# Cross-attention and routed experts on one core: units placed from a table, three unit banks, one bank for both value accumulators

## The chip, the cores and the metric

One core of one Trainium2 chip runs the whole program. Its engines are TensorE (PE), VectorE (DVE), ScalarE (ACT), GpSimd (POOL) and SyncE (SP, which here only issues DMAs). The metric is the device time of one execution in microseconds; the kernel before has a median of 799.98 us over 3 runs (797.36 to 801.27). Lower is better.

## The reference

Eight batch items of 256 rows of width 256 go through a cross-attention block with a residual, and then through a mixture of experts with a residual. Cut to what matters:

```python
x = x + xattn(ctx_1024, layernorm(x), ...)   # 8 heads of 64, per batch item:
    xn, ln = layer_norm(ctx), layer_norm(latents)
    q = ln @ Wq                               # 256 x 512
    k = concat(rope(xn @ Wkv_k), ln @ Wkv_k)  # 512 keys
    v = concat(xn @ Wkv_v, ln @ Wkv_v)
    out = softmax(q k^T / 8) v @ Wo
x = x + ffn(layernorm(x), ...)                # 2048 rows, 8 experts of width 1024, top 2
    scores = xf @ Wr + br; weights = softmax over the 2 best
    out = sum over the 2: w * (gelu(xf @ W1[e] + b1[e]) @ W2[e] + b2[e])
```

## The kernel before, in words

The program has no scheduler: every engine runs a list written by hand, and semaphores alone order the engines. Products in fp16 are made of a high and a low half of each operand (three matmul groups), so nearly every tensor is written twice: ACT makes the high half, DVE or POOL the low half.

**Turns and steps.** The attention runs in eight turns, one batch item each. A turn has 19 steps (`LAST_STEP`). At every even step below 16 PE writes the scores of two (head, query tile) pairs to two of three banks `psS` (L1155); DVE takes the negative maximum (L893), ACT the exponential (L645); at steps 2 to 17 PE transposes the probabilities of two steps earlier into the one bank `psT` (L1164) and ACT copies them out (L641); at even steps from 4 on PE multiplies them with the values into an accumulator `psO` (L1177), one accumulator for a chunk of four pairs, two accumulators in turn.

**Units.** Between these steps stand units: everything else, in pieces that use one PSUM bank `proj` each, of which there are two in rotation. `fill` is PE's part, `evacuate` that of ACT and DVE. For the next batch item: TX, TC (transposed inputs, ACT L590 and L593, POOL splits them), Q0, Q1, L0, L1 (queries and latent keys; ACT writes the high half, then DVE the low half, L848), X0 to X3 (context keys with their rotation, DVE L853 to L856, then a cast on ACT), V0 to V3 (values; ACT copies V0, V2, V3 out at L606, DVE V1). For the present one: R0 to R3 bring the inverted row sums of a chunk into the layout of its accumulator (PE L1104, ACT L608), and DVE multiplies the accumulator by them (L864). For the one before: WO0 and WO1 (output projection), RX, RS, GT, GB, LS (router: transposed rows, scores, places of tokens with the experts, the b2 product, the lists). In the place unit GT, DVE runs a chain of some twenty small operations (`find_places`, L811 to L835).

**What sets the order.** A list gives each unit a whole step; at that step PE fills it behind the value product, ACT empties it behind the exponential, DVE behind the reduction (one row of a list, and the rule of the banks, are quoted below). An engine that waits for one entry of its list holds up all that follow in it.

```python
MID_AT = [("R3", 1), ("WO0", 2), ("WO1", 4), ("TX", 5), ("TC", 6), ("Q0", 7), ("R0", 7), ("Q1", 8), ("L0", 8), ("L1", 9),
...
    def bank(self, u):
        return self.index(u) % 2
```

**Around the turns.** A start makes turn 0's inputs. While the turns run, SP loads expert weights and ACT and DVE split them (L624, L775): two parts a turn, sixteen in the last turn. A tail finishes batch item 7 and the routing, and then 39 tiles of 128 routed rows go through the experts, which use `psS`, `psT`, `proj` and `psO` for themselves (`psH`, `psX`, `psY`).

Of the kernel before, what the change touches and what calls it, by code (L numbers as in the profile page):

```python
# [6 lines left out]
F16 = mybir.dt.float16  # L7
# [38 lines left out]
PROJ = ["TX", "TC", "Q0", "Q1", "L0", "L1", "X0", "X1", "X2", "X3", "V0", "V1", "V2", "V3"]  # L46
OUT = ["R3", "WO0", "WO1"]
RECIP = ["R0", "R1", "R2"]
ROUTE = ["RX", "RS", "GT", "GB"]
FIRST_AT = [("TX", 4), ("TC", 5), ("Q0", 6), ("R0", 7), ("Q1", 7), ("L0", 8), ("L1", 9), ("X0", 10), ("R1", 11), ("X1", 11),  # L50
            ("X2", 12), ("X3", 13), ("V0", 14), ("R2", 15), ("V1", 15), ("V2", 16), ("V3", 17)]
MID_AT = [("R3", 1), ("WO0", 2), ("WO1", 4), ("TX", 5), ("TC", 6), ("Q0", 7), ("R0", 7), ("Q1", 8), ("L0", 8), ("L1", 9),
          ("X0", 9), ("RX", 10), ("X1", 10), ("R1", 11), ("RS", 11), ("X2", 12), ("X3", 13), ("GT", 14), ("V0", 15),
          ("R2", 15), ("V1", 16), ("GB", 16), ("V2", 17), ("V3", 17)]
LS_AT = [MID_AT[0], MID_AT[1], ("LS", 3)] + MID_AT[2:]
LAST_AT = [("R3", 1), ("WO0", 2), ("LS", 3), ("WO1", 4), ("R0", 7), ("RX", 9), ("R1", 11), ("RS", 12), ("GT", 14), ("R2", 15), ("GB", 16)]
START_AT = [(u, 0) for u in PROJ]
TAIL_AT = [(u, 0) for u in OUT + ["LS"] + ROUTE + ["LZ"]]
SB = 3
PB = 3  # L60
LAST_STEP = STEPS + 3
# [9 lines left out]
class Turn:  # L71
# [10 lines left out]
    def bank(self, u):  # L82
        return self.index(u) % 2

    def before(self, u):

        return self.index(u) // 2
# [5 lines left out]
    def freed_before(self, bank, left=0):  # L93

        return (self.units_before + 1 - bank) // 2 - left

    def due(self, s):
        return [u for u in self.units if self.at[u] == s]


def turn_of(b):
    plans = [START_AT, FIRST_AT, MID_AT] + [LS_AT] * (B - 3) + [LAST_AT, TAIL_AT]
    return Turn(b, plans[b + 1], sum(len(plan) for plan in plans[:b + 1]), b < B - 1, b > 0)
# [21 lines left out]

def xlo_before(t):

    return 2 * (t.b + 1)
# [16 lines left out]
def splits_due(t, s):  # L145


    if not t.has_prev:
        return [(0, s // 3 - 1)] if s in (3, 6, 9, 12) else []
    if t.has_next:  # L150
        it, j = divmod(t.b - 1, 2)
        return [(1 + it, 2 * j + (s == 14))] if s in (5, 14) else []
    return [split for at, split in zip(LATE_STEPS, LATE_SPLITS) if at == s]
# [17 lines left out]
def build(nc, io):  # L171
    with ExitStack() as ctx:
# [144 lines left out]
        proj = [psum(f"proj{i}", [P, 512]) for i in range(2)]  # L317
        psS = [psum(f"psS{i}", [P, KEYS]) for i in range(SB)]
        psT = psum("psT", [P, KT, P])
        psO = [psum(f"psO{i}", [P, N]) for i in range(2)]  # L320

        psH = [[psS[0][:], psS[1][:]], [psS[2][:], psT[:].rearrange("p k q -> p (k q)")]]
        psY = [psO[0][:], psO[1][:]]
        psX32 = proj[tail_turn().bank("LZ")][:]
        psX = [t[:].bitcast(F16)[:, 0:2 * D] for t in proj]
# [26 lines left out]
        unit_freed = [sem(f"unit{i}_freed") for i in range(2)]  # L352
# [49 lines left out]
        def _(sp):  # L402
# [78 lines left out]
        def _(pool):  # L481
# [20 lines left out]
            def split_x(nth):  # L502

                for n, i in enumerate((1, 0)):
                    pool.drain()  # L505
                    pool.wait_ge(x32_ready, nth + n)
                    G.tensor_tensor(xT[:, 1, i], x32, xT[:, 0, i], ALU.subtract).then_inc(xlo_ready, 1)
# [19 lines left out]
            split_x(1)  # L527
            split_kx(0, 0)
            norm_in(2)
            split_x(3)  # L530
            split_kx(1, 1)
            for it in range((B - 2) // 2):
                for j in range(2):
                    t = mid_turn(it, j)
                    norm_in(2 * t.b + 1)
                    split_x(2 * t.b + 3)
                    norm_route(2 * t.b + 2)
                    split_kx(t.b + 1, 1 - t.parity)
# [30 lines left out]
        def _(act):  # L569
# [3 lines left out]
            def evacuate(t, u):  # L573
# [31 lines left out]
                elif u[0] == "V":  # L605
                    last = nc.scalar.activation(v[nxt][:, int(u[1]), :], bank[:], ACT.Copy, scale=1.0 / (SX * SW))  # L606
# [7 lines left out]
            def split_hi(e, n):  # L614
# [4 lines left out]
                else:  # L619
                    act.wait_ge(whole_loaded[e - (E - 3)], 32)  # L620
                if isinstance(e, int) and e >= E - 2:
                    act.wait_ge(whole_split, 4 * (e - (E - 3)))
# [7 lines left out]

            def turn(t):
                for s in range(LAST_STEP):
                    for e, n in splits_due(t, s):
                        split_hi(e, n)
                    if 2 <= s < STEPS + 2:
# [5 lines left out]
                        nc.scalar.activation(pT[:, j % 2, r], psT[:], ACT.Copy).then_inc(pt_ready, 1)  # L641
# [5 lines left out]

                    for u in [u for u in t.due(s - 1) if u[0] == "X"] + [u for u in t.due(s) if u[0] != "X"]:
                        evacuate(t, u)
                        if u == "RS":  # L650
                            exp_gap(t)

            act.sem_inc(exp_done, 2)
            act.sem_inc(pt_ready, 1)
# [9 lines left out]
            for u in PROJ:  # L664
                evacuate(start_turn(), u)
# [6 lines left out]
            act.wait_ge(pv_done, STEPS // 2 * (B - 1))  # L672
            for n in range(2):
                act.wait_ge(unit_freed[n], last_turn().freed_before(n))
# [48 lines left out]
        def _(dve):  # L723
# [55 lines left out]
            def choose(t):  # L779
# [5 lines left out]
                for q in range(QT):  # L785
# [3 lines left out]
                V.tensor_copy(idxf[:], idx[:, :, 0:TOPK])  # L789
                dve.wait_ge(egap_ready, t.b)  # L790
# [4 lines left out]
                V.tensor_tensor(pick[:], iota.unsqueeze(1).to_broadcast(flat),  # L795
                                idxf[:].rearrange("p q k -> p (q k)").unsqueeze(2).to_broadcast(flat), ALU.is_equal)
                dve.drain()
                V.tensor_tensor(w12[:, :, 1], egap[:], w12[:, :, 0], ALU.mult)
                picks = pick[:].rearrange("p (q k) e -> p q k e", k=TOPK)
                V.tensor_tensor(chosen[:], picks[:, :, 0, :], picks[:, :, 1, :], ALU.add)  # L800
# [36 lines left out]
            def evacuate(t, u):  # L837
                bank = proj[t.bank(u)]
                nxt = 1 - t.parity
                if u not in ("Q0", "Q1", "L0", "L1", "X0", "X1", "X2", "X3", "V1", "R0", "R1", "R2", "R3", "WO0", "WO1", "RS", "GT", "GB", "LS", "LZ"):  # L840
# [16 lines left out]
                elif u[0] == "V":  # L857
                    freed(t, u, V.tensor_scalar(v[nxt][:, int(u[1]), :], bank[:], 1.0 / (SX * SW), None, ALU.mult))
                elif u[0] == "R" and u[1].isdigit():
# [4 lines left out]
                    V.tensor_tensor(oT[:, c], psO[c % 2][:], oT[:, c], ALU.mult).then_inc(o_ready, 1)  # L864
# [12 lines left out]
                elif u == "GB":  # L877
                    tiles = x_all[:, bass.ds(QT * (t.b - 1), QT), :]
# [9 lines left out]

            def turn(t, nth_in, nth_route):
                for s in range(LAST_STEP):  # L890
                    if s < STEPS:
                        dve.wait_ge(s_filled, STEPS * t.b + s + 1)
                        V.tensor_reduce(negmax[:, s:s + 1], psS[s % SB][:], AX.X, ALU.max,  # L893
                                        negate=True).then_inc(negmax_ready, 1)
                    for e, n in splits_due(t, s):
                        split_lo(e, n)
                    if t.has_next and s == 2:
# [402 lines left out]
```

## Time and profile before

| | us |
|---|---|
| median of 3 runs | 799.98 |
| lowest, highest | 797.36, 801.27 |
| the profiled execution | 799.13 |
| its span, first to last instruction | 797.3 |
| PE, DVE, ACT, POOL busy in the span | 637.4, 481.3, 416.5, 149.7 |

The shares of busy time are means over stages with different limits, so the profile is read stage by stage: a turn begins at the first score matmul of its first pair (L1155), and the routing tail ends at the first transposition of gathered rows. In a timeline, the square bracket at a row's end is the idle time of that engine just before it and what ended it.

### The profile page before, as it was taken

The numbers are of one execution on the slowest core, as the hardware profiler recorded it, in microseconds if no ns is written. First come the engines' busy times: TensorE is split into PE (matmuls) and PEld (weight loads), VectorE is DVE, ScalarE is ACT, GpSimd is POOL, SyncE is SP. The second block draws the span as 40 slices with busy tenths as digits, with TensorE's granted clock in tenths as the row PEclk, the third lists the DMA queues.
The fourth block names the chain that finished last, engine by engine and source line by source line (L and its number), as shares of the span: only waits on it lengthen the run. The fifth ranks groups of instructions, "written<-read, shape, count | busy, mean of one in ns | idle before, by whom it ended". The sixth has DMA issues, their size and how long they took to land.

```text
span 797.3 us, 18293 instructions
## 1 busy us (share of the span) xinstructions
PE 637.4 (80%) x6327; PEld 489.8 (61%) x6328; DVE 481.3 (60%) x1171; ACT 416.5 (52%) x1028; POOL 149.7 (19%) x204
## 2 busy tenths in 40 slices
PE   1969878798698788788788786453999999999960
PEld 1547556366366456456456454343999999999950
DVE  4456467366566566566665668744766666666635
ACT  3376565365364374464465477401656555555536
POOL 2120121020020020021011000002333333333320
PEclk9999999799999999999999999665999999999995
DMA  8311010002001002002002072100111111111118
GB/s 287 121 32 49 1 64 5 0 2 67 2 1 67 1 1 68 1 2 67 1 1 67 28 258 73 53 14 28 40 46 53 39 53 46 46 53 41 51 34 316
DMA packets 28421, 43.39 MB, mean 54 GB/s; under 512 B 3832, under 2 KB 21056, under 8 KB 28352
## 3 DMA queue, kind: packets, MB, share of 16 engines
q1 hardware_dynamic: 23168, 31.69, 12.0%
q0 software_dynamic: 3840, 10.49, 4.1%
q8 instruction: 30, 0.49, 0.3%
q10 hardware_dynamic: 1360, 0.53, 0.2%
q14 instruction: 23, 0.19, 0.1%
HBM read 33.40 MB, written 9.44 MB: 54 GB/s over the span
## 4 chain that ended last, share of the span: by engine, by line
issue 57%; PE 27%; POOLq 9%; DMA 2%; ACT 2%; DVE 2%; DVEq 0%; SPq 0%; POOL 0%; ACTq 0%
PE psO L1230 13%; PE psS L1218 10%; PE psT L1218 3%; POOLq L512 3%; POOLq L488 2%; ACT weights L718 2%; POOLq L505 1%; PE proj L1206 1%; POOLq L518 1%; DMA yrows<-early,yids 1%; POOLq L491 1%; DMA tables<-in_tables 1%; DMA weights<-yrows 0%; POOLq L486 0%; DMA early<-xrows,wcol 0%
## 5 line engine op out<-in xcount | busy, mean ns | idle before, releaser
L1061 PE MATMUL proj<-weights 128*128 128x256 f16 (+1 forms) x960 | 149.3, 309 | 38.5 <-ACT early L606 10.2
L645 ACT ACTIVATE early<-psS,negmax 128x512 f32<-128x512 f32 x128 | 87.9, 687 | 119.0 <-DVE negmax L893 118.9
L1061 PEld LDWEIGHTS proj<-weights 128*128 128x128 f16 x960 | 93.3, 101 | 79.0 <-issue 15.8
L1230 PE MATMUL psO<-weights,early 128*128 x936 | 108.6, 273 | 0.4 <-DVE early L1030 0.4
L641 ACT ACTIVATE early<-psT 128x512 f32<-128x512 f32 x128 | 76.3, 596 | 60.4 <-PE psT L1164 58.1
L893 DVE TENSOR_REDUCE negmax<-psS 128x1 f32<-128x512 f32 x128 | 85.8, 680 | 34.7 <-PE psS L1155 34.7
L1164 PE MATMUL psT<-tables,early 128*128 128x128 f32 x512 | 82.6, 285 | 22.6 <-ACT early L641 22.6
L1230 PEld LDWEIGHTS psO<-weights,early 128*128 128x128 f16 x936 | 88.1, 98 | 11.3 <-issue 0.9
L1164 PEld LDWEIGHTS psT<-tables,early 128*128 128x128 f32 x512 | 57.6, 143 | 55.0 <-issue 46.8
L693 ACT ACTIVATE early<-psS,b1cur 128x128 f32<-128x128 f32 x236 | 67.2, 369 | 39.5 <-PE psS L1218 39.4
L1218 PE MATMUL psS<-early 128*128 128x128 f16 x1416 | 87.1, 221 | 0.0
L1218 PEld LDWEIGHTS psS<-early 128*128 128x128 f16 x1416 | 82.8, 99 | 2.3 <-issue 0.2
L1028 DVE TENSOR_SCALAR early<-early 128x512 f16<-128x512 f32 x78 | 34.3, 440 | 64.5 <-ACT early L693 59.4
L554 POOL DMA_INDIRECT yrows<-early,yids x39 | 39.7, 1017 | 130.8 <-ACT early L700 126.8
L1030 DVE SCALAR_TENSOR_TENSOR early<-early 128x512 f16<-128x512 f32 x78 | 54.0, 692 | 6.2 <-issue 0.5
L1003 DVE COPY early<-weights 128x4096 f16 x40 | 49.3, 1232 | 10.1 <-issue 10.1
L546 POOL DMA_INDIRECT early<-xrows,wcol x41 | 40.5, 989 | 38.1 <-DVEq L1018 21.4
L700 ACT ACTIVATE early<-psO 128x256 f32<-128x256 f32 x39 | 15.0, 384 | 49.1 <-PE psO L1230 49.1
L1109 PE MATMUL proj<-early 128*128 128x256 f32 x128 | 33.3, 407 | 6.0 <-DVE early L864 5.4
L1177 PE MATMUL psO<-early 128*64 128x128 f32 x512 | 36.8, 288 | 0.7 <-ACT early L641 0.7
L683 ACT ACTIVATE early<-proj 128x512 f16<-128x512 f16 x41 | 25.2, 616 | 20.5 <-PE proj L1206 20.5
L864 DVE TENSOR_TENSOR early<-psO,early 128x256 f32<-128x256 f32 x32 | 13.6, 425 | 35.8 <-ACT early L608 31.7
(158 smaller groups left out, 902.8 us busy)
## 6 DMA issues: line engine op xcount, KB each, us to landing
stage<-in_W SPq DMA_DIRECT2D x24, 512.0 KB, 4.0
weights<-in_W SPq DMA_DIRECT2D x4, 1024.0 KB, 6.8
weights<-yrows SPq DMA_DIRECT2D x8, 512.0 KB, 6.9
xrows<-xhl SPq DMA_DIRECT2D x8, 256.0 KB, 2.3
out<-x_all SPq DMA_DIRECT2D x8, 256.0 KB, 3.5
x_all<-in_x SPq DMA_DIRECT2D x1, 1792.0 KB, 10.3
weights<-in_ctx SPq DMA_DIRECT2D x1, 1792.0 KB, 14.8
weights<-in_Wkv SPq DMA_DIRECT2D x2, 512.0 KB, 6.4
```

The source lines that it names most:

```text
L546: G.indirect_dma_start(out=xg[w % 2], out_offset=None, in_=xrows, in_offset=bass.IndirectOffsetOnAxis(ap=xids[:, w:w + 1], axis=0)).then_i ...
L554: G.indirect_dma_start(out=yrows, out_offset=bass.IndirectOffsetOnAxis(ap=yids[:, w:w + 1], axis=0), in_=y[w % 2], in_offset=None).then_in ...
L641: nc.scalar.activation(pT[:, j % 2, r], psT[:], ACT.Copy).then_inc(pt_ready, 1)
L645: nc.scalar.activation(p[:, s % PB], psS[s % SB][:], ACT.Exp, bias=negmax[:, s:s + 1], accum_out=rowsum[:, t.parity, q, hh:hh + 1]).then_i ...
L693: last = nc.scalar.activation(h[i][:, c, :], psH[i][half][:, k * P:(k + 1) * P], ACT.Gelu_apprx_tanh, bias=b1cur[i][:, c:c + 1], scale=1.0 ...
L893: V.tensor_reduce(negmax[:, s:s + 1], psS[s % SB][:], AX.X, ALU.max, negate=True).then_inc(negmax_ready, 1)
L1003: V.tensor_copy(w1cur[i].rearrange("p s c f -> p (s c f)"), weights[:, bass.ds(e * WEXP, WEXP // 2)])
L1030: last = V.scalar_tensor_tensor(hs[i][:, 1, cs, :], h[i][:, cs, :], SH, hs[i][:, 0, cs, :], ALU.mult, ALU.subtract)
L1061: last = mm(out, left[:, a, c], right[:, b, c], start=(n == 0 and c == 0), stop=(n == 2 and c == KC - 1))
L1164: last = tr(psT[:, k, :], p[:, i % PB, k * P:(k + 1) * P], ident)
L1218: last = mm(psH[i][c // 4][:, c % 4 * P:(c % 4 + 1) * P], w1cur[i][:, ws, k, c * P:(c + 1) * P], xgT[i][:, xs, k, :], start=(n == 0 and k ...
L1230: last = mm(psY[i], hs[i][:, xs, c, :], weights[:, bass.ds(base + (ws * FC + c) * D, D)], start=(n == 0 and c == 0), stop=(n == 2 and c == ...
```

## The change

Each unit now has up to three places in quarter steps, one for PE, one for ACT and one for DVE, from a table; at each quarter an engine runs what the table puts there. The few rows below are of a middle turn; None means that this engine has no part in the unit.

```diff
+PLAN = {
...
+    "V3": (1.25, 2.25, None), "LS": (3.5, None, 3.0), "GB": (5.5, None, 5.25), "TX": (4.5, 5.25, None),
...
+    "L1": (10.0, 10.0, 10.25), "X0": (11.25, 13.0, 11.75), "X1": (12.5, 13.5, 12.75), "X2": (12.75, 13.75, 13.5),
+    "X3": (13.5, 16.5, 14.0), "V0": (15.5, 15.0, None), "V1": (16.0, None, 17.0), "R0": (6.25, 6.25, 6.75),
+    "R1": (10.5, 10.0, 12.0), "R2": (14.5, 14.25, 17.0), "RX": (10.5, 11.0, None), "RS": (11.75, None, 12.0),
+    "GT": (16.5, None, 18.75)}
...
+TASKS = {
+    "stats": 0.75, "xhat": 2.5, "route": 5.0, "xn": 8.25,
+    "gap": 12.0, "weigh": 16.0, "sums": 5.0}
...
+UB = 3
+TB = 1
+OB = 1
...
     def bank(self, u):
-        return self.index(u) % 2
+        return self.index(u) % UB
...
-        proj = [psum(f"proj{i}", [P, 512]) for i in range(2)]
+        proj = [psum(f"proj{i}", [P, 512]) for i in range(UB)]
...
-        psO = [psum(f"psO{i}", [P, N]) for i in range(2)]
...
+        psO = [psum(f"psO{i}", [P, N]) for i in range(2)] if OB == 2 else (lambda both: [both[:, i] for i in range(2)])(psum("psO", [P, 2, N]))
...
-                        if q == 0 and IC * t.b + c >= 2:
-                            pe.wait_ge(o_ready, IC * t.b + c - 1)
-                        pe.wait_ge(pt_ready, 1 + STEPS * t.b + 2 * j + 2)
+                        if q == 0 and IC * t.b + c >= OB:
+                            pe.wait_ge(o_ready, IC * t.b + c - OB + 1)
+                        pe.wait_ge(pt_ready, TB + STEPS * t.b + 2 * j + 2)
...
+                    if s < STEPS and s % 2 == 0:
+                        for i in (s, s + 1):
+                            dve.wait_ge(s_filled, STEPS * t.b + i + 1)
+                            V.tensor_reduce(negmax[:, i:i + 1], psS[i % SB][:], AX.X, ALU.max,
+                                            negate=True).then_inc(negmax_ready, 1)
...
             sp.wait_ge(pv_done, STEPS // 2 * (B - 1))
-            for n in range(2):
-                sp.wait_ge(unit_freed[n], last_turn().freed_before(n))
-            sp.wait_ge(kx_lo, IC * B)
             for i, e in enumerate((E - 3, E - 2)):
+                if e == E - 2:
+                    sp.wait_ge(unit_filled, last_turn().nth("V3"))
```

In words, besides: `psO` is one bank with two halves, and the value product of a chunk waits until DVE has multiplied the chunk before it (`o_ready`). V2 and V3 of a batch item are filled at the start of its own turn instead of at the end of the turn before. The b2 product GB of a batch item moves into the following turn; the tail gets one more, GY. DVE's reductions come two at a time, at even steps. The work behind the router scores is cut in two: `choose` ends with the chosen experts, and `weigh` (weights, gates) has a place of its own. At a turn's start PE waits only for L0, L1 and the context keys, and for V0 to V3 at the first value product. POOL does the router's norm between its two splits. The value accumulator of every second expert tile is the third unit bank, that of the others a half of `psO`. The last turn has the same table with a few later places (`LATE_PLAN`, `LATE_TASKS`), and its weight splits stand three quarters of a step later than before.

**Place 1: PE, end of turn 1 and start of turn 2** (`psS` scores, `psT` transpositions, `psO` value products, `proj` units; 128x512 are V units). Before:

```order
L1164 MATMUL psT<-tables,early 128x128 x4
L1177 MATMUL psO<-early 64x128 x8
L1061 MATMUL proj<-weights 128x512 x6
L1136 MATMUL proj<-b,gT 128x256 x2
L1164 MATMUL psT<-tables,early 128x128 x4
L1061 MATMUL proj<-weights 128x512 x12
L1177 MATMUL psO<-early 64x128 x8
L1155 MATMUL psS<-weights 128x512 x6
L1104 MATMUL proj<-tables,early 128x128 x2
L1155 MATMUL psS<-weights 128x512 x6
```

Now:

```order
L1128 MATMUL proj<-weights 128x512 x12
L1235 MATMUL psT<-tables,early 128x128 x4
L1191 MATMUL proj<-tables,g 8x128 x2
L1196 MATMUL proj<-chosen,square 128x8 x3
L1199 MATMUL proj<-chosen,square 128x8 x2
L1252 MATMUL psO<-early 64x128 x8
L1235 MATMUL psT<-tables,early 128x128 x4
L1252 MATMUL psO<-early 64x128 x8
L1224 MATMUL psS<-weights 128x512 x6
L1128 MATMUL proj<-weights 128x512 x12
L1171 MATMUL proj<-tables,early 128x128 x2
L1224 MATMUL psS<-weights 128x512 x6
```

V2 and V3 have moved from ahead of the last value product to between the first two score pairs of the next turn, and GT (L1191 to L1199) to ahead of the last two value products.

**Place 2: DVE, end of turn 2** (`negmax` is the reduction of scores; `psO,early` the multiplication of an accumulator; `rinv` and `rowsum` the inverted sums; `tables<-tables` is the last operation of GT's places). Before:

```order
L835 TENSOR_TENSOR tables<-tables 128x4
L893 TENSOR_REDUCE negmax<-psS 128x1
L864 TENSOR_TENSOR early<-psO,early 128x256
L858 TENSOR_SCALAR early<-proj 128x512
L879 TENSOR_TENSOR x_all<-proj,x_all 128x512
L884 RECIPROCAL rinv<-rowsum 128x4
L887 COPY early<-rinv 128x256
L893 TENSOR_REDUCE negmax<-psS 128x1 x2
```

Now:

```order
L972 TENSOR_REDUCE negmax<-psS 128x1 x2
L849 TENSOR_SCALAR den<-egap 128x2
L852 RECIPROCAL w<-den 128x2
L854 TENSOR_TENSOR w<-egap,w 128x2
L856 TENSOR_TENSOR gk<-pick,w 128x32
L857 COPY w_all<-w 128x4
L860 TENSOR_TENSOR g<-gk 128x16
L918 TENSOR_TENSOR early<-psO,early 128x256
L912 TENSOR_SCALAR early<-proj 128x512
L938 RECIPROCAL rinv<-rowsum 128x4
L941 COPY early<-rinv 128x256
L927 COPY gT<-proj 8x256
```

The chain of GT, which ended ahead of the turn's last reduction, now begins behind all of the turn's other work (L927) and runs up to the first two reductions of the next turn.

**Place 3: DVE, middle of turn 3** (`weights<-proj,weights` is the low half of Q0; `xn` and `xhl` the router's rows). Before:

```order
L893 TENSOR_REDUCE negmax<-psS 128x1 x2
L848 SCALAR_TENSOR_TENSOR weights<-proj,weights 128x512
L864 TENSOR_TENSOR early<-psO,early 128x256
L760 TENSOR_SCALAR xn<-x_all,rmv,rrstd 128x256 x2
L765 TENSOR_SCALAR xhl<-xn 128x2x256
L768 SCALAR_TENSOR_TENSOR xhl<-xn,xhl 128x256 x2
L893 TENSOR_REDUCE negmax<-psS 128x1
```

Now:

```order
L972 TENSOR_REDUCE negmax<-psS 128x1 x2
L902 SCALAR_TENSOR_TENSOR weights<-proj,weights 128x512
L918 TENSOR_TENSOR early<-psO,early 128x256
L808 TENSOR_SCALAR xn<-x_all,rmv,rrstd 128x256 x2
L813 TENSOR_SCALAR xhl<-xn 128x2x256
L816 SCALAR_TENSOR_TENSOR xhl<-xn,xhl 128x256 x2
L972 TENSOR_REDUCE negmax<-psS 128x1 x2
```

The order of these entries is kept: R0's multiplication (L918) stays behind the low half of Q0 and ahead of the router's rows; what is new is that the reductions around them are pairs, and that PE's value product of chunk 1 now waits for this multiplication.

## Rows read from the trace of the kernel before

**Rows 1.** Stages: us, busy us of each engine (instructions), granted clock, DMA share, GB/s.
```profile
38.44:90.34 51.90, 42.93 (x374) 28.86 (x374) 29.21 (x60) 33.50 (x73) 7.86 (x13) 0.97 0.10 31
90.34:154.96 64.62, 53.44 (x418) 35.37 (x417) 37.16 (x107) 32.33 (x73) 8.57 (x15) 0.92 0.07 22
154.96:216.31 61.35, 50.46 (x421) 34.41 (x421) 37.48 (x108) 32.33 (x73) 8.58 (x15) 0.97 0.07 23
216.31:277.65 61.34, 50.57 (x421) 34.50 (x421) 37.38 (x108) 32.33 (x73) 8.57 (x15) 0.97 0.07 22
...
461.75:517.36 55.61, 35.46 (x295) 24.32 (x293) 42.84 (x94) 37.42 (x71) 0.89 (x2) 0.89 0.42 138
517.36:550.73 33.37, 12.22 (x50) 9.31 (x50) 18.32 (x78) 0.80 (x2) 3.43 (x4) 0.60 0.04 12
```
**Rows 2.** Waits of PE in turn 3: us in total, times, longest.
```profile
PE proj L1061 <- ACT weights L606: 3.2, 1, 3.2
PE proj L1061 <- DVE weights L848: 2.1, 1, 2.1
PE psS L1155 <- ACT early L645: 1.8, 2, 1.3
PE psT L1164 <- ACT early L641: 1.6, 2, 0.8
PE proj L1119 <- DVE weights L856: 0.7, 1, 0.7
PE proj L1104 <- ACT weights L593: 0.7, 1, 0.7
PE proj L1104 <- DVE carry L817: 0.5, 1, 0.5
PE proj L1074 <- DVE weights L744: 0.2, 1, 0.2
```
**Rows 3.** Timeline of PE in turn 3: start us, us, line, operation, count, idle before.
```profile
236.56 1.09 PE L1177 MATMUL psO<-early 128*64 128x128 f32 x16
...
253.65 1.09 PE L1177 MATMUL psO<-early 128*64 128x128 f32 x16
...
262.51 1.46 PE L1061 MATMUL proj<-weights 128*128 128x512 f16 x6
...
265.27 1.09 PE L1177 MATMUL psO<-early 128*64 128x128 f32 x16
269.52 2.74 PE L1061 MATMUL proj<-weights 128*128 128x512 f16 x6 [3.16 <-ACT weights L606]
272.20 1.31 PE L1136 MATMUL proj<-b,gT 8*128 8x256 f32 x4
```
**Rows 4.** Timeline of DVE in turn 3 and the start of turn 4.
```profile
237.62 0.43 DVE L864 TENSOR_TENSOR early<-psO,early 128x256 f32<-128x256 f32 x1 [0.19 <-issue]
...
253.39 0.42 DVE L864 TENSOR_TENSOR early<-psO,early 128x256 f32<-128x256 f32 x1 [1.52 <-ACT early L608]
...
263.51 0.41 DVE L873 COPY gT<-proj 8x256 f32<-8x256 f32 x1
...
267.40 0.17 DVE L835 TENSOR_TENSOR tables<-tables 128x4 f32<-128x4 f32 x1
267.49 0.68 DVE L893 TENSOR_REDUCE negmax<-psS 128x1 f32<-128x512 f32 x1
269.87 0.42 DVE L864 TENSOR_TENSOR early<-psO,early 128x256 f32<-128x256 f32 x1 [1.70 <-ACT early L608]
...
278.50 1.29 DVE L893 TENSOR_REDUCE negmax<-psS 128x1 f32<-128x512 f32 x2 [3.81 <-PE psS L1155]
```
**Rows 5.** Timeline of ACT in turn 3.
```profile
268.20 0.69 ACT L645 ACTIVATE early<-psS,negmax 128x512 f32<-128x512 f32 x1 [4.50 <-DVE negmax L893]
268.79 0.19 ACT L645 ACTIVATION_READ_ACCUMULATOR early<-psS,negmax 128x1 f32 x1
...
269.62 0.61 ACT L641 ACTIVATE early<-psT 128x512 f32<-128x512 f32 x1
```

More of the change, by code:

```diff
@@ L46, with planned @@
 PROJ = ["TX", "TC", "Q0", "Q1", "L0", "L1", "X0", "X1", "X2", "X3", "V0", "V1", "V2", "V3"]
-OUT = ["R3", "WO0", "WO1"]
[L48 to L58, printed above, removed]
+PLAN = {
[7 rows of a table added]
+LATE_PLAN = dict(PLAN, **{
+    "RX": (9.5, 9.5, None), "RS": (12.25, None, 11.75), "GT": (17.5, None, 18.5)})
+TASKS = {
+    "stats": 0.75, "xhat": 2.5, "route": 5.0, "xn": 8.25,
+    "gap": 12.0, "weigh": 16.0, "sums": 5.0}
+LATE_TASKS = dict(TASKS, **{
+    "route": 5.75, "xn": 8.5, "gap": 14.5, "weigh": 14.5})
+SPLITS_AT = [1.75, 12.75]
+VALUES = ["V2", "V3"]
+NEXT = ["TX", "TC", "Q0", "Q1", "L0", "L1", "X0", "X1", "X2", "X3", "V0", "V1"]
+SUMS = ["R0", "R1", "R2"]
+OUT = ["R3", "WO0", "WO1"]
+ROUTE = ["RX", "RS", "GT"]
+LISTED = ["LS", "GB"]
+def planned(plan, *groups):
+    units = sum(groups, [])
+    return sorted(((u, plan[u][0]) for u in units), key=lambda unit: unit[1])
+START_AT = [(u, 0) for u in PROJ if u not in ("V2", "V3")]
+FIRST_AT = planned(PLAN, VALUES, NEXT, SUMS)
+SECOND_AT = planned(PLAN, VALUES, OUT, NEXT, SUMS, ROUTE)
+MID_AT = planned(PLAN, VALUES, LISTED, OUT, NEXT, SUMS, ROUTE)
+LAST_AT = planned(LATE_PLAN, VALUES, LISTED, OUT, SUMS, ROUTE)
+TAIL_AT = [(u, 0) for u in ("R3", "LS", "GB", "WO0", "WO1", "RX", "RS", "GT", "GY", "LZ")]
 SB = 3
 PB = 3
+UB = 3
+TB = 1
+OB = 1
 LAST_STEP = STEPS + 3
@@ L351, in build @@
         unit_filled = sem("unit_filled")
-        unit_freed = [sem(f"unit{i}_freed") for i in range(2)]
+        unit_freed = [sem(f"unit{i}_freed") for i in range(UB)]
         s_filled = sem("s_filled")
@@ L663, in _ @@
             act.wait_ge(gb_ready, 1)
-            for u in PROJ:
+            for u in start_turn().units:
                 evacuate(start_turn(), u)
@@ L887, in invert_sums, with planned_here @@
                 V.tensor_copy(oT[:, c].rearrange("p (q r d) -> p q r d", q=QT, r=2), sums).then_inc(rinv_ready, 1)
+            def planned_here(t, s, nth_in, nth_route):
+                tasks = t.tasks()
+                if t.has_next and s == tasks["stats"]:
+                    stats_in(t.b + 1)
+                if t.has_next and s == tasks["xhat"]:
+                    xhat_in(t.b + 1, nth_in)
+                for u in t.evacuated_at(s, 2):
+                    evacuate(t, u)
+                for c in range(IC):
+                    if s == tasks["sums"] + 4 * c:
+                        invert_sums(t, c)
+                if t.has_prev and s == tasks["route"]:
+                    dve.drain()
+                    for q in range(QT):
+                        stats_route(t.b - 1, q)
+                if t.has_prev and s == tasks["xn"]:
+                    xn_route(t.b - 1, nth_route)
+                if t.has_prev and s == tasks["weigh"]:
+                    weigh(t)
+                for e, n in splits_due(t, s):
+                    split_lo(e, n)
@@ L899, in turn @@
[L899 to L910 removed]
+                    planned_here(t, s, nth_in, nth_route)
@@ L1066, in fill @@
                 first = isinstance(t.b, int) and t.b == -1
-                if not (first and t.units.index(u) < 2):
+                if not (first and t.units.index(u) < UB):
                     pe.wait_ge(unit_freed[t.bank(u)], t.before(u))
```

166 lines of the change are left out of this document (90 added, 76 removed), and 2 rows, old and new, of the table PLAN.

## The prediction

> **What bounds the kernel now.** I read four views: the table by stage, the waits of TensorE in one turn, and the timelines of PE, DVE and ACT in that turn.
>
> The table [rows 1] cuts the 797.3 us at the first score matmul of each turn. Start 38.4 us; turn 0, 51.9; turn 1, 64.6; turns 2 to 6 from 154.96 to 461.75, 306.8 us or 61.36 each; the last turn up to the multiplication of R3, 55.6; routing tail 33.4; the rest is experts and output, which the change leaves as they are. In turn 3 PE is busy for 50.57 of 61.34 us, DVE for 37.4, ACT for 32.3: PE is the bound, and it stands still for 10.8 us. In the last turn it is DVE, 42.8 of 55.6 us against 35.5 on PE.
>
> The waits of turn 3 [rows 2] split those 10.8 us. The largest, 3.2 us, is unit V1 on the bank of V0. Its story is in the timelines: DVE runs the places of GT from 263.51 to 267.57 [rows 4], so the last reduction comes at 267.49, the last exponential at 268.20 after 4.50 us of idle ACT [rows 5], V0 is copied out only behind it, and V1 starts at 269.52 [rows 3]. It then takes 2.74 us where V0 took 1.46, and GB behind it 1.31 us: the granted clock of the turn is 0.97 [rows 1], that is, after this idle stretch PE ran for a while at the lower of its two levels (1.2 instead of 2.4 GHz). V1 loses 1.28 us by that and GB, by the same ratio, 0.6. At the full level PE's work is 50.6 - 1.9 = **48.7 us a turn**.
>
> **The change, part by part.** The sum is made against the profiled execution: 799.13 us, 1.8 above its span and 0.9 below the median 799.98.
>
> *Places in a middle turn.* No PE work is added or removed; I take the waits of [rows 2] one by one through the new order.
> - V1 on V0 (3.2) and the lower level behind it (1.9): GT's places now stand at the very end of DVE's turn, behind R2, V1 and the last sums, and beside them PE has the last two value products and a transposition. No exponential waits for them, V0 has three banks to rotate over. Gone; what is late next is the first reduction of the next turn, behind the 4.06 us of places.
> - Scores on exponentials (1.8): 1.3 of it is the second pair at the turn's start. Now V2 and V3 (1.46 each) and R3 stand between the first two pairs, 3.3 us of cover. The first exponential must also wait for GT's places; I keep 0.5 for that.
> - The unit on DVE's lower half of Q0 (2.1): with a third bank the unit that needs this bank is one later. Gone, but the product of chunk 1 now waits for R0's multiplication, which stands just behind that lower half: 0.5 kept.
> - Transpositions on ACT's copies (1.6): psT is still one bank, and a copy still stands before each next transposition; units stand between most of them. I keep 0.8, half in the last two of the turn.
> - R0 on ACT's TX (0.7): still the bank of TX, 0.6 kept.
> - The rest (RS on X0, R2 on GT's carry, TC): 1.4; RS stands a pair later, GT comes after R2. 0.4 kept.
>
> Kept together 0.5 + 0.5 + 0.8 + 0.6 + 0.4 = 2.8, so a middle turn is 48.7 + 2.8 = **51.5 us**, 9.9 less. DVE is then busy for 37.4 of 51.5 us, 73%, and ACT 63%: not bounds, if their order is right. Five turns: 306.8 - 257.5 = **-49.3**. Turn 1 has the same work but for LS and GB, and its clock was 0.92; I give it the same 51.5: **-13.1**.
>
> *Start and turn 0.* V2 and V3 leave the start: two units of 1.46 us, 2.9, of which I take 2.4, as the transposition of b1 and its copy must still follow. In turn 0 they stand between the first pairs, where PE now waits (it is busy for 42.93 of 51.9 us), and take the place of the next batch's V2 and V3 at its end: of 9 us idle I take 3.6. Together **-6**.
>
> *Last turn.* All 16 weight splits stay on DVE and ACT, so DVE's 42.8 us stay; of its 12.8 us idle, the part behind GT's places (the final splits start late, because the last exponential does) goes. I take **-4**, between +3 (V2 and V3 are now work of this turn too, 1.46 us each on PE) and -8.
>
> *Added waits.* With one bank for both accumulators PE's value product of a chunk waits for DVE's multiplication of the chunk before; behind it on PE stand all units and the next scores. Worked out below as a rival; in the sum it is the 0.5 above. SP's second load of a whole expert now waits for V3 of the last turn; queued behind it are a row store and the last four part loads. V3 stands at place 1.25, while SP comes there only after two part loads that DVE frees at 2.75 and 3.75: nothing. ACT's wait for V3 before a split at 6.75: nothing, likewise. POOL does the routing norm between its two splits of x: X0, which needs the second, stands five steps later: nothing. If that cover were gone it would be below 1.2 us a turn. The b2 product moves into the next turn, the tail has one more (GB, GY): one vector addition, hidden behind the wait for WO0. The experts read one half bank and one whole bank in place of two: nothing.
>
> Sum: -49.3 - 13.1 - 6 - 4 = -72.4; 799.1 - 72.4 = **727 us**.
>
> **Row against rule.** The row: at 253.39 DVE multiplies chunk 1 out of one accumulator for 0.42 us, while PE starts chunk 2 in the other at 253.65 [rows 3, 4]. With one bank this overlap cannot be. The Trainium skill, Perfetto Trace Analysis, section Matmuls, says that independent matmul groups should rotate through different PSUM banks, so that the evacuation of one overlaps the next group; PSUM — Partial Sum Buffer, section on bank collisions, adds that two engines on one bank collide even at different columns. The trace agrees so far as it shows the overlap. By that rule the merged bank gives time back, and the third unit bank wins it; by the rows the first is the rival that follows.
>
> **Rivals.**
>
> *The shared bank stalls PE (0.17).* With the old places the multiplications of R0, R1, R2 would come too late: they end at 238.05, 253.81 and 270.29, and the next chunk's product starts at 236.56, 253.65 and 265.27 [rows 3, 4], so with 0.1 us for the signal 1.6 + 0.3 + 5.1 = 7.0 us a turn. The new table puts R1 behind X0's rotation and R2 behind the weighing, both still ahead of the product that needs them; what decides is whether DVE is there in time. At half that price, 3.5 us in each of turns 0 to 6, +24.5: **751 us** (up to 776 at the whole). For it: R0 hangs on ACT's Q0, which hangs on both transposed inputs. Against: DVE has 14 us free in a turn.
>
> *PE at its floor (0.13).* Only 0.8 us of waits remain in turns 1 to 6: 49.5 each, -12, and the last turn gives 8: **711 us**.
>
> *Paired reductions put the softmax in line (0.04), slower.* DVE now takes two reductions together and runs units ahead of them; if every pair and every transposition were exposed, PE would wait per pair for two reductions and an exponential, 1.29 + 0.69 + 0.19 = 2.2 us, and per transposition for a copy, 0.61 + 0.15 [rows 4, 5]: 8 x 2.2 + 16 x 0.76 = 29.6 us a turn, 78.3 us; six turns 470 against 371.4, with no gain elsewhere **897 us**. It decides from 12.7 us of such waits in a turn; now there are 3.4 [rows 2].
>
> *The change only moves the waits (0.02).* The 10.8 us come back at other places: about **797 us**.
>
> **How the numbers follow.** Forecast 0.64, its own range 716 to 739 (middle turns of 49.8 to 53.5). A measurement here tells about 0.5%, 4 us, from no change. Faster: 0.64 + 0.17 + 0.13 = 0.94; same 0.02; slower 0.04. The range takes in the floor and the shared bank at half price: 711 to 751; what lies outside is 0.06 of the last two rivals and the far half of the second.
>
> **What would show it.** Right: middle turns of 51 to 52 us in the table by stage, clock near 1.00, no wait of V1 above 0.5 us, the second score pair right behind R3, PE above 94% busy. A shared-bank stall would show as waits of the psO products on DVE's multiplication (R0 to R2). The floor would show as waits under 1 us a turn; the slower rival as scores waiting for ACT's exponentials at every pair. The forecast is wrong if a middle turn is above 54 us, or if the last turn grows because the value units and the shared bank delay the final splits.

## The result, and the profile after

The changed kernel takes 717.38 us (median of 4 runs, 716.52 to 718.44) beside 798.67 us for the kernel before in the same session: a ratio of 0.898, 95% interval 0.8949 to 0.9011. The profiled execution took 718.44 us with a span of 716.3. The forecast was 727 (711 to 751): the time lies inside the range, but two of its terms were far off, one of them with the wrong sign.

The table by stage, cut as in [rows 1] at the first score matmul of a turn (us, busy us of each engine with instructions, granted clock, DMA share, GB/s): turns 0 to 4.

```profile
34.71:80.96 46.25, 41.45 (x374) 28.18 (x375) 29.41 (x60) 33.03 (x72) 8.74 (x13) 1.00 0.11 35
80.96:129.09 48.13, 46.27 (x413) 33.09 (x412) 35.41 (x100) 32.00 (x73) 10.42 (x15) 1.00 0.09 29
129.09:177.88 48.79, 47.76 (x423) 34.00 (x421) 37.34 (x108) 32.10 (x73) 10.35 (x15) 1.00 0.09 29
177.88:227.12 49.24, 47.65 (x421) 34.02 (x420) 37.84 (x110) 32.08 (x73) 10.12 (x15) 1.00 0.09 28
227.12:276.53 49.41, 47.81 (x422) 34.02 (x421) 37.64 (x109) 32.10 (x73) 10.32 (x15) 1.00 0.08 28
```

The last turn up to R3's multiplication, and the routing tail:

```profile
374.66:438.29 63.63, 42.97 (x315) 28.01 (x313) 44.27 (x100) 38.42 (x73) 0.89 (x2) 0.82 0.36 121
438.29:471.22 32.93, 11.72 (x45) 8.69 (x46) 19.26 (x79) 0.80 (x2) 3.42 (x4) 0.60 0.04 12
```

Subtracting stage by stage from [rows 1]:

| stage | before | after | measured | predicted |
|---|---|---|---|---|
| start and turn 0 | 90.34 | 80.96 | -9.4 | -6 |
| turn 1 | 64.62 | 48.13 | -16.5 | -13.1 |
| turns 2 to 6 | 306.79 | 245.57 | -61.2 | -49.3 |
| last turn | 55.61 | 63.63 | **+8.0** | -4 |
| tail | 33.37 | 32.93 | -0.4 | 0 |

The stages give -79.5, experts and output 1.5 less, together the 81.0 us of the two spans. In turn 3 PE is now busy for 47.65 of 49.24 us (97%) at a granted clock of 1.00, where it was 50.57 of 61.34 at 0.97.

The waits of PE in turn 3, in place of the eight of [rows 2] (us, times, longest):

```profile
PE psO L1252 <- ACT early L694: 0.7, 1, 0.7
PE psT L1235 <- ACT early L694: 0.5, 1, 0.5
PE proj L1176 <- DVE early L918: 0.4, 1, 0.4
```

PE at the start of turn 3 (start us, us, line, operation, count):

```profile
177.88 0.82 PE L1224 MATMUL psS<-early 64*128 64x512 f16 x6
178.63 2.76 PE L1128 MATMUL proj<-weights 128*128 128x512 f16 x12
181.23 0.38 PE L1171 MATMUL proj<-tables,early 128*128 128x128 f32 x2
181.54 0.82 PE L1224 MATMUL psS<-early 64*128 64x512 f16 x6
```

DVE and then ACT at the same place:

```profile
179.31 0.17 DVE L889 TENSOR_TENSOR tables<-tables 128x4 f32<-128x4 f32 x1
179.39 1.28 DVE L972 TENSOR_REDUCE negmax<-psS 128x1 f32<-128x512 f32 x2
```
```profile
180.11 0.69 ACT L699 ACTIVATE early<-psS,negmax 128x512 f32<-128x512 f32 x1 [3.31 <-DVE negmax L972]
```

The places of GT still hold up the first reduction: they end at 179.48, 1.6 us after the turn began, and ACT stands idle for 3.31 us. But PE meanwhile runs V2 and V3 (2.76 us) and R3, and the second score pair starts at 181.54 with no wait. The 3.2 us of V1 and the lower level behind it [rows 2, 3] are gone.

In the last turn the waits of PE are of another kind:

```profile
PE psO L1252 <- DVE early L918: 9.1, 2, 5.2
PE proj L1145 <- DVE xnT L886: 4.7, 1, 4.7
PE psT L1235 <- ACT early L694: 3.3, 3, 2.2
PE proj L1181 <- DVE xn L808: 2.2, 1, 2.2
PE psS L1224 <- ACT early L699: 0.8, 2, 0.5
```

9.1 us are the value products of chunks 2 and 3, waiting for DVE to multiply the chunk before out of the shared bank. PE, then DVE:

```profile
410.04 1.98 PE L1252 MATMUL psO<-early 128*64 128x128 f32 x16 [3.94 <-DVE early L918]
...
425.46 1.98 PE L1252 MATMUL psO<-early 128*64 128x128 f32 x16 [5.19 <-DVE early L918]
```
```profile
404.63 1.23 DVE L823 SCALAR_TENSOR_TENSOR weights<-stage,weights 128x1024 f16<-128x1024 f32 x1 [1.19 <-ACT weights L670]
...
408.14 1.23 DVE L823 SCALAR_TENSOR_TENSOR weights<-stage,weights 128x1024 f16<-128x1024 f32 x1
409.56 0.42 DVE L918 TENSOR_TENSOR early<-psO,early 128x256 f32<-128x256 f32 x1 [0.19 <-issue]
...
423.57 1.23 DVE L823 SCALAR_TENSOR_TENSOR weights<-stage,weights 128x1024 f16<-128x1024 f32 x1 [1.20 <-ACT weights L670]
424.99 0.42 DVE L918 TENSOR_TENSOR early<-psO,early 128x256 f32<-128x256 f32 x1 [0.19 <-issue]
...
430.10 1.23 DVE L823 SCALAR_TENSOR_TENSOR weights<-stage,weights 128x1024 f16<-128x1024 f32 x1 [4.24 <-ACT weights L670]
```

Both multiplications stand behind weight splits of 1.23 us. Ahead of the first are also the choice of the experts (405.95 to 408.06) and a split that waited 1.19 us for ACT's half; the split just ahead of the second waited 1.20 us for it. After each of the two stalls the same sixteen matmuls take 1.98 us instead of 1.09, the lower of PE's two levels; the stage's clock is 0.82. The stall then runs round the engines, as ACT shows:

```profile
428.52 0.60 ACT L694 ACTIVATE early<-psT 128x512 f32<-128x512 f32 x1 [4.98 <-PE psT L1235]
429.02 2.00 ACT L670 ACTIVATE weights<-stage 128x1024 f16<-128x1024 f32 x2
435.08 1.06 ACT L670 ACTIVATE weights<-stage 128x1024 f16<-128x1024 f32 x1 [4.07 <-DMA stage<-in_W]
```

ACT waits 4.98 us for a transposition that comes late on PE; its half of the next split stands behind that copy, and DVE idles for 4.24 us until it has it. DVE has the most work of all engines in this turn, and loses time to a stall of PE that its own queue made. The 4.7 us at L1145 belong to the end of the turn: the lists (LS) wait for GT's places on DVE. At the end a split waits 4.07 us for its load, as the stage it goes to came free late; R3's multiplication, which ends the turn, stands behind it.

### The profile page after: what moved, and what is told of

It is laid out like the page before. It is cut to its first block, busy times and chain, and to the rows that moved or that the text cites. A ratio compares the mean times of both kernels' runs of the same rounds, so it can differ in the third digit from the quotient of the medians.

```text
span 716.3 us, 18314 instructions
## 1 busy us (share of the span) xinstructions
PE 618.0 (86%) x6327; PEld 487.1 (68%) x6328; DVE 483.6 (68%) x1171; ACT 414.8 (58%) x1028; POOL 160.7 (22%) x204
## 4 chain that ended last, share of the span: by engine, by line
issue 51%; PE 31%; POOLq 12%; DMA 3%; DVE 2%; ACT 2%; DVEq 0%; SPq 0%; POOL 0%; ACTq 0%
PE psS L1293 11%; PE psO L1305 7%; PE proj L1305 7%; POOLq L551 5%; PE psT L1293 4%; POOLq L527 2%; PE proj L1281 1%; ACT weights L766 1%; POOLq L544 1%; POOLq L557 1%; DMA weights<-yrows 1%; POOLq L535 1%; POOLq L530 1%; DMA yrows<-early,yids 1%; DMA tables<-in_tables 1%
## 5 line engine op out<-in xcount | busy, mean ns | idle before, releaser
L1128 PE MATMUL proj<-weights 128*128 128x256 f16 (+1 forms) x960 | 139.8, 298 | 4.9 <-POOL weights L546 4.9
L1128 PEld LDWEIGHTS proj<-weights 128*128 128x128 f16 x960 | 91.4, 99 | 44.4 <-issue 13.5
L972 DVE TENSOR_REDUCE negmax<-psS 128x1 f32<-128x512 f32 x128 | 81.9, 681 | 7.1 <-PE psS L1224 7.0
L1305 PE MATMUL psO<-weights,early 128*128 x480 | 55.7, 273 | 0.3 <-issue 0.2
L1305 PE MATMUL proj<-weights,early 128*128 x456 | 52.9, 273 | 0.0
L1305 PEld LDWEIGHTS psO<-weights,early 128*128 128x128 f16 x480 | 45.4, 98 | 5.8 <-issue 0.7
L1305 PEld LDWEIGHTS proj<-weights,early 128*128 128x128 f16 x456 | 42.9, 98 | 5.0
L1252 PEld LDWEIGHTS psO<-early 128*64 128x64 f32 x512 | 28.9, 143 | 17.1 <-DVE early L918 10.3
L823 DVE SCALAR_TENSOR_TENSOR weights<-stage,weights 128x1024 f16<-128x1024 f32 x24 | 29.4, 1225 | 14.9 <-ACT weights L670 13.7
```

The costliest lines, as they stand in the source:

```text
L972: V.tensor_reduce(negmax[:, i:i + 1], psS[i % SB][:], AX.X, ALU.max, negate=True).then_inc(negmax_ready, 1)
L1128: last = mm(out, left[:, a, c], right[:, b, c], start=(n == 0 and c == 0), stop=(n == 2 and c == KC - 1))
L1252: last = mm(psO[c % 2][r * HD:(r + 1) * HD, q * P:(q + 1) * P], v[t.parity][:, k, (2 * c + r) * HD:(2 * c + r + 1) * HD], pT[:, j % 2, r, ...
L1305: last = mm(psY[i], hs[i][:, xs, c, :], weights[:, bass.ds(base + (ws * FC + c) * D, D)], start=(n == 0 and c == 0), stop=(n == 2 and c == ...
```

## The experiments

Eight kernels ran, in two sessions of four. All ratios are to the kernel before in the same session; each edit is to the changed kernel, unless a base is named.

**Two unit banks (e1).** The table stays, the third unit bank goes, and the value accumulators have a bank each again.

```diff
-UB = 3
+UB = 2
-OB = 1
+OB = 2
```

> Table of places kept, but two unit banks and two accumulator banks as before the change. Theory A (the gain of the middle turns comes from the places, the third unit bank is spare, and the shared accumulator bank only hurts in the last turn): middle turns 49 to 50.5 us against 49.1, last turn about 55 us against 63.6, total 708 to 718. Theory B (the places work only with the third unit bank): units wait for banks again, at least the 2.1 us on the lower half of Q0 in each of six middle turns, so middle turns of 51.2 us or more and a total of 722 us or more even with a short last turn.

Measured: 774.28 us, ratio 0.9702 (0.9681 to 0.9724). Turns 2 to 6 take 58.3 us in the mean, 9.2 more than with three banks; the last turn takes 61.7, 1.9 less. So the table with the banks of before wins only 24 of the 81 us, and Theory B holds, with far more than the 2.1 us a turn that it gave as the least. The last turn, in which no accumulator is shared here, is still 6.1 us above the kernel before, so, though two unit banks cost time there too, the shared bank is hardly the whole of its growth. The waits of PE in its turn 3:

```profile
PE proj L1128 <- ACT weights L635: 2.2, 1, 2.2
PE proj L1176 <- ACT early L648: 1.7, 1, 1.7
PE proj L1176 <- DVE x_all L921: 1.5, 1, 1.5
PE proj L1141 <- ACT weights L635: 1.2, 1, 1.2
PE proj L1128 <- DVE weights L902: 0.9, 1, 0.9
PE psO L1252 <- ACT early L694: 0.7, 1, 0.7
PE proj L1171 <- DVE weights L910: 0.5, 1, 0.5
```

All but the psO line are units that wait for their bank's copies on ACT or DVE; none of those six lines is left with three banks. V0 and V1 are not among them; they run in one piece even with two banks:

```profile
245.95 2.75 PE L1128 MATMUL proj<-weights 128*128 128x512 f16 x12
```

**The wait without the sharing (e2).** As e1, two accumulators, but PE waits for the multiplication of the chunk before as if they shared a bank.

```diff
-                        if q == 0 and IC * t.b + c >= OB:
-                            pe.wait_ge(o_ready, IC * t.b + c - OB + 1)
+                        if q == 0 and IC * t.b + c >= 1:
+                            pe.wait_ge(o_ready, IC * t.b + c)
```

> As the kernel with two unit banks and two accumulator banks, but the value product of a chunk waits for the multiplication of the chunk before, as with one bank. Theory A (the wait is the price of the shared bank, and it is paid in the last turn alone): middle turns within 0.3 us of the run without this wait, last turn about 8 us longer, total about 8 us more than that run. Theory B (the wait costs in every turn): 1 us or more in each middle turn, total 14 us or more above. Theory C (the last turn grew for the later splits and the value units in it, not for this wait): total within 2 us of the run without the wait.

Measured: 779.74 us, ratio 0.9759 (0.9728 to 0.979), 5.5 us over e1. Turns 1 to 6 together are 347.9 against 345.0 us; the last turn is 65.8 against 61.7, and only there a value product waits for DVE (in turns 1 to 6 the one wait of the value products is 0.7 us, on ACT):

```profile
PE psO L1252 <- DVE early L918: 9.1, 2, 5.2
```

It is the line of the changed kernel's last turn to the digit. So most of the price of one bank for both accumulators falls in the last turn, some 4 us of 5.5 here, and the wait alone makes it, for in e2 no bank is shared. Theories B and C fall by their totals; Theory A names the right turn, but gave it 8 us and the middle turns at most 0.3 where 0.5 was measured, which no wait of a value product explains.

**GT early again (e3).** Three unit banks, the weighing and GT back ahead of the last scores.

```diff
-    "GT": (16.5, None, 18.75)}
+    "GT": (13.75, None, 14.25)}
...
-    "gap": 12.0, "weigh": 16.0, "sums": 5.0}
+    "gap": 12.0, "weigh": 13.0, "sums": 5.0}
```

> The changed kernel with the weighing at 13.0, GT on PE at 13.75 and its DVE chain at 14.25, ahead of the last pair of reductions, in turns 1 to 6. Theory A (the chain of GT ahead of the last reductions was what cost 3.2 us of idle PE and the lower clock behind it): PE waits 3 to 4 us in each of six turns, 52 to 54 us a turn, total 735 to 747. Theory B (the third bank and the earlier value units would cover it): under 1 us a turn, total 717 to 724.

Measured: 757.84 us, ratio 0.9489 (0.9465 to 0.9513), 40 us more than the changed kernel, and more than the 747 at which Theory A ended; turns 1 to 6 take 54.8 to 57.9 us, 42.2 us more together, 7.0 each. PE near the end of its turn 3:

```profile
231.04 0.38 PE L1191 MATMUL proj<-tables,g 128*8 128x128 f32 x2 [2.04 <-DVE g L860]
...
240.41 1.09 PE L1235 MATMUL psT<-tables,early 128*128 128x128 f32 x4 [3.13 <-ACT early L694]
241.43 1.98 PE L1252 MATMUL psO<-early 128*64 128x128 f32 x16
```

ACT ahead of it:

```profile
238.51 0.69 ACT L699 ACTIVATE early<-psS,negmax 128x512 f32<-128x512 f32 x1 [4.74 <-DVE negmax L972]
...
239.67 0.60 ACT L694 ACTIVATE early<-psT 128x512 f32<-128x512 f32 x1
```

A stall behind GT's places is back, but not at V1, which runs with V0 in one piece (234.53, 2.75 us): it has moved to a transposition, whose bank `psT` ACT copies out only behind the late exponential. The lower level follows it (1.98 us for 1.09; clock 0.91 to 0.97 in turns 1 to 6), and 2.04 us go to GT's own wait for the weights; this second wait is what Theory A left out. Bank and order are both needed for the short turn, each against waits of its own.

**Multiplications ahead of the splits (e4).** In the last turn alone R1 and R2 are multiplied earlier on DVE.

```diff
-    "RX": (9.5, 9.5, None), "RS": (12.25, None, 11.75), "GT": (17.5, None, 18.5)})
+    "RX": (9.5, 9.5, None), "RS": (12.25, None, 11.75), "GT": (17.5, None, 18.5),
+    "R1": (10.5, 10.0, 10.5), "R2": (14.5, 14.25, 14.5)})
```

> The changed kernel with the multiplications of R1 and R2 in the last turn at 10.5 and 14.5 on DVE, right behind the pair of reductions and ahead of the weight splits, instead of 12.0 and 17.0. Theory A (9.1 us of the last turn are PE waiting for these two multiplications, queued behind splits on DVE): the last turn falls from 63.6 to 54 to 57 us, total 708 to 711. Theory B (the last turn is bound by the splits and the stage loads behind them): the waits move to the splits, last turn 62 us or more, total 715 or more.

Measured: 711.98 us, ratio 0.892 (0.890 to 0.894). The last turn falls from 63.6 to 57.3 us, and no value product waits for DVE any more. The bank is still shared: what cost 6.4 us was the multiplication's place in DVE's queue. Both numbers lie just outside Theory A's bounds (57 and 711) and far from Theory B's.

**The spare bank for the transpositions (e5).** Two unit banks, as in e1, but the freed bank goes to `psT`, and the accumulators still share theirs.

```diff
-UB = 3
-TB = 1
+UB = 2
+TB = 2
```

> The changed kernel with two banks for the units and the freed bank given to the transposed probabilities (two banks for them); the value accumulators still share one. Theory: the units need the third bank, because a unit's bank is freed only by ACT's and DVE's copies that stand in their own queues; a second bank for the transpositions takes away at most the waits on ACT's copies, 0.5 us in the changed kernel's turn 3 and 2 us in a turn with two unit banks. Middle turns of 56 to 58 us, 762 to 775 us in all. Rival: any spare bank does, and the gain is of the rotation as a whole: middle turns of 49 to 51 us, 715 to 730 us.

Measured: 777.27 us, ratio 0.9764 (0.9732 to 0.9797); turns 2 to 6 take 58.2 us in the mean, e1's 58.3. Against the changed kernel this run moves one bank and nothing else: the bank is worth 9 us a turn with the units. With the transpositions it brings nothing that shows: the run nearest to it, e2, has one `psT` and the same wait of the value products, and a ratio of 0.9759. Time and turns end slightly above the theory's ranges (775 and 58); the rival is far off.

**V2 and V3 behind the second pair (e6).**

```diff
-    "R3": (1.25, 1.25, 1.0), "WO0": (2.75, None, 3.0), "WO1": (4.0, None, 4.75), "V2": (0.5, 1.25, None),
-    "V3": (1.25, 2.25, None), "LS": (3.5, None, 3.0), "GB": (5.5, None, 5.25), "TX": (4.5, 5.25, None),
+    "R3": (1.25, 1.25, 1.0), "WO0": (2.75, None, 3.0), "WO1": (4.0, None, 4.75), "V2": (2.25, 2.75, None),
+    "V3": (2.5, 3.75, None), "LS": (3.5, None, 3.0), "GB": (5.5, None, 5.25), "TX": (4.5, 5.25, None),
```

> The changed kernel with V2 and V3 of a turn moved from in front of the second score pair to behind it. Theory: they are the cover of the first exponentials. Without them PE has only R3 (0.4 us) between the first two pairs; the second pair then waits for an exponential as it did before the change, 1.3 us or up to 2, in each of turns 1 to 6, and part of it returns in turn 0 and the last one: middle turns of 50.5 to 51.5 us, 726 to 732 us in all. Rival: the first reductions and exponentials are early enough in any case, as nothing but the places of GT stands ahead of them: middle turns stay at 49.1 to 49.5, 716 to 719 us.

Measured: 746.27 us, ratio 0.9354 (0.9327 to 0.9381), 29 us more, twice the largest rise that the theory allowed. The waits of its turn 3 (52.4 us):

```profile
PE psS L1224 <- ACT early L699: 2.0, 1, 2.0
PE proj L1176 <- ACT early L648: 1.6, 1, 1.6
PE psO L1252 <- ACT early L694: 0.7, 1, 0.7
PE psT L1235 <- ACT early L694: 0.5, 1, 0.5
```

The 2.0 us on the first exponential are the expected ones. The theory left out that the value units still have to be emptied: WO0 and WO1 come behind them, and one now waits 1.6 us for ACT's copy. Turns 2, 4 and 6 also run at a clock of 0.97 and take 53.6 to 54.2 us. Over turns 2 to 6 that is 20.4 us, the last turn adds 4.7, start, turn 0 and turn 1 3.3.

**Single reductions (e7).**

```diff
-                    if s < STEPS and s % 2 == 0:
-                        for i in (s, s + 1):
+                    if s < STEPS:
+                        for i in (s,):
```

> The changed kernel with each reduction of the scores at its own step again in place of two together. Theory: the pairs are of little weight; the second exponential of a pair comes a step later, its transposition needs it only then, and PE is bound by its own work: middle turns of 49 to 50.5 us, 715 to 727 us in all. Rival, that the pairs carry the gain: the second reduction falls behind the units' copies on DVE, exponentials come late, and scores wait at each pair: middle turns of 53 us and more, over 740 us. A second rival, the slower case of the prediction in small: pairs hold up the softmax, and single ones are faster, 705 to 713 us.

Measured: 743.0 us, ratio 0.9324 (0.9301 to 0.9346), 26 us more. By the total the rival's bound is met, by its place it is not: middle turns are 50.9 us, 1.8 more (the theory allowed 50.5), with 2.5 us of transpositions waiting for ACT's copies. 12 us are the last turn's, 75.6 us:

```profile
PE psO L1252 <- DVE early L918: 10.0, 2, 6.8
PE psT L1235 <- ACT early L694: 10.0, 5, 3.1
```

The lines fit a chain in which a second reduction, queued behind splits, makes late first its exponential, then the transposition, then ACT's split and the next split on DVE; no run takes this chain apart. The rival of the prediction by which pairs hold up the softmax falls: in this table pairs are worth some 26 us.

**The end without the last splits (e8).** On e4: the last two splits go behind the tail's routing norm, R3's multiplication goes ahead of GT's places, and the output products ahead of LS and GB.

```diff
-TAIL_AT = [(u, 0) for u in ("R3", "LS", "GB", "WO0", "WO1", "RX", "RS", "GT", "GY", "LZ")]
+TAIL_AT = [(u, 0) for u in ("R3", "WO0", "WO1", "LS", "GB", "RX", "RS", "GT", "GY", "LZ")]
...
-    return [split for at, split in zip(LATE_STEPS, LATE_SPLITS) if at + 0.75 == s]
+    return [split for at, split in zip(LATE_STEPS, LATE_SPLITS[:14]) if at + 0.75 == s]
...
             turn(last_turn())
-            for u in tail_turn().units:
+            evacuate(tail_turn(), "R3")
+            for split in LATE_SPLITS[14:]:
+                split_hi(*split)
+            for u in tail_turn().units[1:]:
                 evacuate(tail_turn(), u)
...
+                if not t.has_next and s == 18.0:
+                    evacuate(tail_turn(), "R3")
...
-            evacuate(t, "R3")
-            evacuate(t, "LS")
-            evacuate(t, "GB")
...
             xn_route(t.b - 1, 2 * B)
+            evacuate(t, "LS")
+            evacuate(t, "GB")
+            for split in LATE_SPLITS[14:]:
+                split_lo(*split)
```

> The run with the multiplications ahead of the splits (711.98 us) and, in addition, the end of the last turn in another order: the last two splits, which wait for their loads, stand behind the routing norm of the tail, R3's multiplication stands ahead of GT's places, and the output products ahead of the sums LS and the b2 product. Theory: what is left of the long last turn is the end of DVE's queue: R3's product was ready at 423 us and its multiplication came at 431, behind the places of GT (4.1 us) and splits that wait for loads on the last two stages. The output products then start 6 to 7 us earlier, and the places run beside them: 704 to 707 us. Rival: the end is set by other work of the tail (the routing of the last batch on DVE, or the splits that now stand in it and the experts that need them), and the time only moves behind: 710 to 713 us.

Measured: 706.48 us, ratio 0.8862 (0.8843 to 0.8881), the fastest version. Its last turn and tail:

```profile
374.62:426.18 51.56, 41.53 (x307) 27.34 (x305) 38.35 (x80) 36.58 (x71) 0.90 (x2) 0.83 0.39 132
426.18:460.70 34.52, 12.11 (x53) 8.89 (x54) 25.18 (x100) 2.91 (x4) 3.42 (x4) 0.60 0.11 36
```

The last turn is 12.1 us shorter than the changed kernel's, the tail 1.6 longer. Part of this is where the stage ends: that is R3's multiplication, and GT's places and two splits now come behind it. Turn and tail together take 86.1 us, for 90.0 in e4, 96.6 in the changed kernel and 89.0 in the kernel before. PE starts the output products at 426.75, directly behind R3's multiplication and 4.9 us earlier than in e4 (the theory had 6 to 7); GT's places run beside them. The time lies in the theory's range.

## Why the prediction was right and wrong

**Middle turns: mechanism right, term mis-sized.** The forecast of 51.5 us was 48.7 of PE's work and 2.8 of kept waits; measured were 47.7 and 1.6. The work term was 1.0 us too long, and not for the clock: e1's turn 3 has a granted clock of 1.00, seven waits, and PE busy for 48.6. A part of it is that neighbouring groups of matmuls overlap in the timeline of PE by 4.4 us in turn 3 before, 4.9 in e1 and 5.6 now (estimates, from starts and lengths of the rows); no run isolates it. Of the five kept waits three did not come at all (the first pair, R0 with the product of chunk 1, R0 on the bank of TX). For transpositions on ACT's copies 0.8 was kept and 0.5 came. The other 0.7 is new: the last value product now waits for ACT's copy, as V2 and V3 no longer stand ahead of it. The rest was 0.4, as written, but by luck: it is the output product WO0 waiting for R3's multiplication, none of the three waits (RS, R2, TC) for which it was kept.

The steps behind it stand in the rows: no V1 wait, the second score pair right behind R3, clock 1.00, PE above 94%; the turn itself, 49.1 us, is below the 51 to 52 named. The story of V1 itself had a cause too many: its wait is gone in e1 with two banks and in e3 with GT early, and in the table's order V0 stands directly ahead of V1, so that with two banks or three they never share one. What the third bank takes away are the waits of other units (e1), and what GT's later places take away is a late exponential that would stall a transposition (e3); e6 shows that V2 and V3 are what hides GT's places. Undone one by one, bank, order of GT, cover and pairs cost 9.2, 7.0, 4.1 and 1.8 us in a middle turn, 22 together, while all changes of the table and the banks gained 12.3: the parts lean on each other, and no share of the gain belongs to one of them alone.

**Turn 1, start and turn 0: mis-sized the same way.** Turn 1 got the same 51.5 and took 48.1. Start and turn 0 gave 3.7 and 5.7 us, for 2.4 and 3.6 foreseen; no run takes these apart.

**Last turn: the sign was wrong.** The step that failed is the one among the added waits by which PE's value product of a chunk waits for DVE's multiplication of the chunk before, and which entered the sum as 0.5 us. That was read off a middle turn and not asked of the last one, where the same place in the table lies behind a split that waits for ACT. The text named this turn as the one that would show it wrong, and gave the rival of the shared bank 3.5 us in each of turns 0 to 6; the rival came true in the one turn that it left out. e2 puts its wait there, e4 takes 6.4 us back by two numbers of the table. What then remained, 57.3 against the predicted 51.6 us, lies by e8 at the end of the turn: R3's multiplication stood behind GT's places and two splits, of which the last waits for its load. With it ahead of them the stage takes 51.56, but GT's places and the splits then fall into the tail; turn and tail together are 2.9 us below the kernel before, where the forecast had 4. PE is also busy for 42.97 us in this turn, for 35.46 before: V2, V3, a second b2 product and a second list (LS) are new in it, and more of it runs at the lower level (clock 0.82 for 0.89). This did not set the length, as PE is busy for 41.5 us in e8's 51.56. That the foreseen 4 us would come without this was the second error of the step: the places of GT had moved, but still ahead of the multiplication that ends the turn.

**Rivals.** The slower rival's sum, 29.6 us of exposed waits, is 29.8 by its own terms, and its 0.15 stands in no row; nothing hangs on either. The total lies between the forecast and the floor: the floor's middle turns (49.5 foreseen, 49.1 measured) with a last turn of the shared-bank kind. That the time came out within 10 us of the forecast is partly luck: two errors of opposite sign stood in the sum (-18.7 and +12).

**Row against rule.** The rows of e1, e2 and e5 decide what the prediction left between the two. A bank more for the units' rotation is worth 9 us in each middle turn (e5), the wait that comes with a bank less for the accumulators costs 5.5 us in all (e2), and a bank more for the transpositions gives nothing that shows (e5 beside e2). The Trainium skill, Perfetto Trace Analysis, section Matmuls, has independent groups rotate through different banks so that emptying one overlaps the next group; the runs agree for the units, whose copies wait in two long queues, and for the accumulators in the last turn alone.

## What to carry to other kernels

Here the spare PSUM bank was worth most to the group whose copies stand in two long queues. So count, for each rotation, how late the copy that frees a bank comes, and give up the bank whose copy is on time. A wait that is free in the steady turns has to be asked again of each turn whose queues hold other work: here the last one cost 8 us where a term of 4 us gain stood. When several edits are undone singly and the losses add up to more than the gain, as here, each leans on others, and the worth of one can't be told without the rest.

## What the runs showed of the hardware

A stall of PE costs more than its length: in the last turn the products behind idle stretches of 3.94 and 5.19 us took 1.98 us instead of 1.09, and in e3 those behind 3.13 us likewise, one transposition later. What brings the lower level on isn't settled by these runs: in e6 turns 2 and 3 have the same two main waits (1.8 and 1.6 us; 2.0 and 1.6 us), yet the granted clock is 0.97 in the one and 1.00 in the other:

```profile
132.35:185.91 53.56, 49.38 (x422) 34.88 (x421) 37.42 (x108) 31.95 (x73) 9.77 (x15) 0.97 0.08 26
185.91:238.35 52.44, 47.70 (x421) 34.15 (x421) 37.93 (x110) 32.06 (x73) 9.78 (x15) 1.00 0.08 26
```

Three unit banks and a bank for each accumulator at once were not tried: that is one bank more than the kernel has laid out now (three `psS`, three `proj`, `psT` and `psO`).
